# A two-layer vision tower on one core: second layer's first norm in groups of 3, 4, 3 tiles, one-pass ranks, constant products in TensorE's gaps

## The edit

In the second layer's first norm (number 2) the groups hold tiles (9, 0, 1), (2, 3, 4, 5) and (6, 7, 8) instead of (9, 0, 1, 2, 3), (4, 5, 6, 7) and (8). The two arrays of sums are loaded in pieces of 2, 4 and 3 tiles, one by SyncE's queue and one by ScalarE's. The first chunk's QKV products, in banks 0 and 1, stand ahead of the second and third group's transposes. Ranks of "above the threshold" and "equal to it" are taken in one pass on TensorE instead of two passes and a separate count. The tables that say which expert a slot belongs to are computed behind the lists of token indices, and SyncE and ScalarE wait for them there. Products of constants (bf16, 128x512, result unused) stand in TensorE's stream in the last rounds of the search, ahead of and between the index products, and ahead of the first layer's experts.

```diff
-GROUPS = [[(NT - 1, 0, 1, 2, 3), (4, 5, 6, 7), (8,)], [(0, 1, 2, 3), (4, 5, 6, 7), (8, NT - 1)]]
+ROW_GROUPS = [(0, 1, 2, 3), (4, 5, 6, 7), (8, NT - 1)]
+GROUPS = [[(NT - 1, 0, 1, 2, 3), (4, 5, 6, 7), (8,)], ROW_GROUPS, [(NT - 1, 0, 1), (2, 3, 4, 5), (6, 7, 8)], ROW_GROUPS]
+JOINS = [(0, 2), (2, 6), (6, 9)]
+IMAGES_OF = {0: (0, 14, 28, B), 2: (0, 7, 21, B)}
+T_SHIFT = [0, 0, 256, 0]
 ORDER = [[i for g in groups for i in g] for groups in GROUPS]
-GEND = [[5, 9, 10], [4, 8, 10]]
+GEND = [[sum(map(len, groups[:g + 1])) for g in range(3)] for groups in GROUPS]
...
-        sel = sb("sel", [128, NT, E], bf16)
-        eqm = sb("eqm", [128, NT, E], bf16)
+        marks = sb("marks", [128, 2, NT, E], bf16)
+        sel, eqm = marks[:, 0, :, :], marks[:, 1, :, :]
         ev = [sb(f"ev{i}", [128, E]) for i in range(3)]
+        ties = sb("ties", [128, 4 * E])
+        need = sb("need", [128, 1])
...
+        QKV1_BANKS = [(0, 1), (4, 5)]
...
+        def load_sums(eng, k, dst):
+
+            for r in range(RING):
+                eng.wait_ge(L[0][f"scat{r}"], 16 * ((TILES[0] + RING - 1 - r) // RING))
+            eng.dma_start(dst[0:B, NT - 1, :], y_rows[k][NPT:TOK, :]).then_inc(s["ld_y_cls"], 16)
+            for g, (n0, n1) in enumerate(JOINS):
+                eng.dma_start(dst[:, n0:n1, :], y_rows[k][128 * n0:128 * n1, :].rearrange("(n p) w -> p n w", p=128)
+                              ).then_inc(s[f"ld_y_{g}"], 16)
...
-                sp.wait_ge(a["idx_ready"], 1)
+                sp.wait_ge(a["idx_ready"], 3)
...
-                    for r in range(RING):
-                        sp.wait_ge(a[f"scat{r}"], 16 * ((TILES[0] + RING - 1 - r) // RING))
-                    for k, dst in ((0, H), (1, XN)):
-                        sp.dma_start(dst[0:B, NT - 1, :], y_rows[k][NPT:TOK, :]).then_inc(s["ld_y_cls"], 16)
-                    for g in range(3):
-                        for k, dst in ((0, H), (1, XN)):
-                            sp.dma_start(dst[:, 4 * g:min(4 * g + 4, NT - 1), :],
-                                         y_rows[k][512 * g:min(512 * g + 512, NPT), :].rearrange("(n p) w -> p n w", p=128)
-                                         ).then_inc(s[f"ld_y_{g}"], 16)
+                    load_sums(sp, 0, H)
...
-                pool.wait_ge(a["idx_ready"], 2)
+                pool.wait_ge(a["idx_ready"], 1)
...
+                        o = 128 * i + T_SHIFT[n]
+                        last = pe.transpose(T[:, m, o:o + ROWS[i]], XN[0:ROWS[i], i, CK * m:CK * (m + 1)],
...
-            def ranks(src, l, n):
-
-
-                pe.wait_ge(l["sel_ready"], n)
-                m = src[:, :, :].rearrange("p n e -> p (n e)")
-                R, T9 = PS[:, 2, 0:NT * E], E * (NT - 1)
+            def ranks(l, ms):
+
+                pe.wait_ge(l["sel_ready"], 1)
+                m = marks[:, 0:ms, :, :].rearrange("p m n e -> p m (n e)")
+                R = PS[:, 2, 0:ms * NT * E].rearrange("p (m n) -> p m n", m=ms)
+                C = PS[:, 3, 0:ms * E].rearrange("p (m n) -> p m n", m=ms)
+                T9 = E * (NT - 1)
 
                 def add(o, lhsT, rhs):
                     pe.matmul(o, lhsT, rhs, start=False, stop=True, skip_group_check=True)
                 pe.matmul(R, orders[:, O_TRI:O_TRI + 128], m, start=True, stop=True, skip_group_check=True)
                 for k in range(1, NT - 1):
-                    add(R[:, E * k:T9], orders[:, O_ONE:O_ONE + 128], m[:, 0:T9 - E * k])
+                    add(R[:, :, E * k:T9], orders[:, O_ONE:O_ONE + 128], m[:, :, 0:T9 - E * k])
                 for k in range(NT - 1):
-                    add(R[:, E * k:E * (k + 1)], orders[:, O_CP + 128 * k:O_CP + 128 * (k + 1)], m[:, T9:T9 + E])
+                    add(R[:, :, E * k:E * (k + 1)], orders[:, O_CP + 128 * k:O_CP + 128 * (k + 1)], m[:, :, T9:T9 + E])
                 for k in range(NT - 1):
-                    add(R[0:B, T9:T9 + E], orders[:, O_PC + B * k:O_PC + B * (k + 1)], m[:, E * k:E * (k + 1)])
+                    add(R[0:B, :, T9:T9 + E], orders[:, O_PC + B * k:O_PC + B * (k + 1)], m[:, :, E * k:E * (k + 1)])
                 for k in range(NT):
-                    last = pe.matmul(PS[:, 3, 0:E], orders[:, O_ONE:O_ONE + 128], m[:, E * k:E * (k + 1)],
+                    last = pe.matmul(C, orders[:, O_ONE:O_ONE + 128], m[:, :, E * k:E * (k + 1)],
                                      start=(k == 0), stop=(k == NT - 1))
                 last.then_inc(l["rank_done"], 1)
+
+            def spare(n):
+
+                for _ in range(n):
+                    pe.matmul(PS[:, 7, :], identb[:, :], orders[:, 0:512], start=True, stop=True, skip_group_check=True)
 
             def search(l):
                 if l is L[0]:
                     pe.wait_ge(s["ld_orders"], 16)
-                for r in range(SR + 1):
+                for r in range(SR):
                     pe.wait_ge(l["cnt_ready"], r + 1)
-                    if SW <= r < SR:
+                    if r >= SW:
                         pe.matmul(PS[:, 1, 0:128 // GP], gcnt[:, 0:1].broadcast_to([128, 128]), group_of[:, :], start=True, stop=True
                                   ).then_inc(l["tot_ready"], 1)
+                        spare(4)
...
+                        spare(2 if u else 12)
...
-            ranks(eqm, l, 1)
-            ranks(sel, l, 2)
+            ranks(l, 2)
             slot_lists(0, l)
+            spare(14)
             all_experts(0, l)
...
-            for g in range(3):
-                transposes(2, g)
...
-                    pe.wait_ge(s["evac_a"], EVAC_BASE[3])
-                    pe.wait_ge(s["evac_d"], EVAC_BASE[3])
-                for bank, ms, done, used in ((4, QV_TILES, "qv_done", "qv_evac"), (5, KV_TILES, "kv_done", "kv_evac")):
-                    if c >= 1:
+                if c < 2:
+                    pe.wait_ge(s["evac_a"], EVAC_BASE[3] if c else EVAC_BASE[2] + 2)
+                    pe.wait_ge(s["evac_d"], EVAC_BASE[3] if c else EVAC_BASE[2] + 2)
+                qv, kv = QKV1_BANKS[c > 0]
+                for bank, ms, done, used in ((qv, QV_TILES, "qv_done", "qv_evac"), (kv, KV_TILES, "kv_done", "kv_evac")):
+                    if c >= 2:
...
+            transposes(2, 0)
             chunk_qkv(0)
+            transposes(2, 1)
+            transposes(2, 2)
+            chunk_qkv(1)
             value_rows(0).then_inc(l["v_done"], 1)
-            chunk_qkv(1)
             scores1(0)
...
-                act.wait_ge(l["idx_ready"], 1)
+                act.wait_ge(l["idx_ready"], 3)
                 for i in range(TILES[a]):
                     hidden(i, i % 2)
 
             experts(0, l)
 
-            evacuate(2, (0, 1, 2))
+            load_sums(act, 1, XN)
+            evacuate(2, (0,))
...
             take_qv(0)
+            evacuate(2, (1, 2))
+            take_qv(1)
             act.wait_ge(l["v_done"], 1)
             take_values(0)
-            take_qv(1)
...
-                t = slice(4 * g, min(4 * g + 4, NT - 1))
+                t = slice(*JOINS[g])
...
-                then(dve.tensor_scalar(gtmp[1][:], gtmp[0][:], tf, None, ALU.is_gt))
-                then(dve.memset(cnt[:], 0.0))
-                dve.tensor_reduce(cnt[:, 0:1], gtmp[1][:], AX.XY, ALU.add).then_inc(l["cnt_ready"], 1)
-                dve.tensor_scalar(eqm[:], gtmp[0][:], tf, None, ALU.is_equal).then_inc(l["sel_ready"], 1)
-                dve.wait_ge(l["tot_ready"], SR + 1)
-                then(dve.tensor_scalar(ms[:], PS[:, 1, 0:1], -1.0, float(TOPK), ALU.mult, ALU.add))
+                step(dve.tensor_scalar(sel, gtmp[0][:], tf, None, ALU.is_gt))
+                step(dve.tensor_scalar(eqm, gtmp[0][:], tf, None, ALU.is_equal))
+                settle()
+                dve.nop().then_inc(l["sel_ready"], 1)
+
                 dve.wait_ge(l["rank_done"], 1)
-                then(dve.tensor_copy(ev[0][:], PS[:, 3, 0:E]))
-                then(dve.tensor_tensor_scan(ev[1][:], numbers[:, N_ONE:N_ONE + E], ev[0][:], 0.0, ALU.mult, ALU.add))
-                then(dve.tensor_tensor(ev[2][:], ev[1][:], ev[0][:], ALU.subtract))
-                then(dve.tensor_tensor(gtmp[2][:], PS[:, 2, 0:NT * E].rearrange("p (n e) -> p n e", e=E),
-                                       ev[2][:, :].unsqueeze(1).broadcast_to([128, NT, E]), ALU.add))
-                dve.wait_ge(l["sel_ready"], 1)
-                then(dve.scalar_tensor_tensor(gtmp[2][:], gtmp[2][:], ms[:], eqm[:], ALU.is_lt, ALU.mult))
-                then(dve.tensor_tensor(sel[:], gtmp[2][:], gtmp[1][:], ALU.add))
-                dve.tensor_tensor(gates[:], gtmp[0][:], sel[:], ALU.mult).then_inc(l["gates_ready"], 1)
-                dve.memset(ms[:], 0.0).then_inc(l["sel_ready"], 1)
+                above, tied, base, room = (ties[:, E * k:E * (k + 1)] for k in range(4))
+                then(dve.tensor_copy(ties[:, 0:2 * E], PS[:, 3, 0:2 * E]))
+                step(dve.tensor_reduce(need[:], above, AX.X, ALU.add))
```

(117 more changed lines are left out.)

## The computation

```python
# h: [32 images, 37 tokens, 192], B*N = 1184 tokens
h = concat(cls_tok, patches @ W_proj + b_proj)
h = h + attn0(layernorm(h))      # quantized, integer softmax
h = h + ffn0(layernorm(h))
h = h + attn1(layernorm(h))      # causal, 12 heads, relative keys
h = h + ffn1(layernorm(h))

# ffn0: of all (expert, token) pairs the 2 * 1184 with the largest score
scores = softmax(xf @ gate_weight.T).T
vals, idx = top_k(scores.reshape(-1), 2 * S)      # ties: lowest index first
gate = zeros(E * S).at[idx].add(vals).reshape(E, S)
y = einsum('es,esd->sd', gate, mlp_e(xf))         # 8 experts, 192 -> 768 -> 192

# ffn1: each token to its argmax expert, times the probability
```

## Baseline

| what | value |
|---|---|
| median of 3 executions | 586.67 us (583.18 to 595.16) |
| the profiled execution, its time | 587.79 us |
| its span | 586.0 us |
| TensorE busy | 435.5 us, 74% |
| VectorE busy | 287.1 us, 49% |
| ScalarE busy | 189.7 us, 32% |
| GpSimd busy | 181.2 us, 31% |
| chain that ended last | PE 53%, DVE 17%, issue 14%, DMA 6%, POOL 3%, ACT 3% |
| mean granted TensorE clock | 0.782 |

### Its profile

How to read it: one execution, slowest core, us unless ns; L and a number is a source line. 1 busy time by engine, 2 the same in 40 slices (tenths; PEclk the granted TensorE clock), 3 DMA queues, 4 the chain that set the end, 5 groups by cost and what they waited for, 6 DMA issues and landing times.

```text
span 586.0 us, 12035 instructions
## 1 busy us (share of the span) xinstructions
PE 435.5 (74%) x3953; PEld 387.4 (66%) x3953; DVE 287.1 (49%) x1002; ACT 189.7 (32%) x498; POOL 181.2 (31%) x173
## 2 busy tenths in 40 slices
PE   6878974247322389999999708999997735999992
PEld 6865644126222278989999607999986634888992
DVE  3576769995667722322223253655454653222321
ACT  0244678651002333333433203233251101333330
POOL 3011011221002744555553414444411103344321
PEclk9996575555555579999999958888766656999998
DMA  8600004004200037887874380000000323598360
GB/s 299 203 6 9 9 4 167 2 1 125 80 0 5 12 83 197 221 223 199 222 203 102 63 290 1 1 3 1 1 3 0 112 71 81 168 295 278 116 200 19
DMA packets 35469, 59.72 MB, mean 102 GB/s; under 512 B 12432, under 2 KB 24896, under 8 KB 35296
## 3 DMA queue, kind: packets, MB, share of 16 engines
q1 hardware_dynamic: 28208, 48.48, 25.9%
q0 software_dynamic: 6896, 10.31, 9.1%
q10 hardware_dynamic: 320, 0.38, 0.2%
HBM read 49.81 MB, written 8.89 MB: 100 GB/s over the span
## 4 chain that ended last, share of the span: by engine, by line
PE 53%; DVE 17%; issue 14%; DMA 6%; POOL 3%; ACT 3%; SPq 1%; ACTq 0%; DVEq 0%; POOLq 0%
PE psum L816 12%; PE psum L801 9%; PE psum L806 6%; PE psum L864 5%; PE psum L710 4%; DMA W<-in_f_w 3%; PE psum L731 3%; PE psum L527 2%; PE psum L914 2%; PE psum L545 2%; POOL S L438 2%; DVE R L1615 1%; DVE XN L1274 1%; PE psum L794 1%; DVE R L1520 1%
## 5 line engine op out<-in xcount | busy, mean ns | idle before, releaser
L1095 ACT ACTIVATE R<-psum,later 128x128 f32<-128x128 f32 x258 | 71.3, 376 | 121.6 <-PE psum L806 121.5
L816 PE MATMUL psum<-W,R 128*128 128x192 f32 x516 | 94.8, 334 | 3.6 <-ACT R L1095 3.0
L816 PEld LDWEIGHTS psum<-W,R 128*128 128x128 f32 x516 | 82.7, 190 | 9.0 <-ACT R L1095 3.7
L1663 DVE TENSOR_TENSOR OB<-psum,R 128x192 f32<-128x192 f32 x43 | 15.4, 358 | 138.2 <-PE psum L816 138.2
L801 PE MATMUL psum<-XTG,W 128*128 128x128 f32 x516 | 68.0, 283 | 2.9 <-DMA W<-in_f_w 2.8
L801 PEld LDWEIGHTS psum<-XTG,W 128*128 128x128 f32 x516 | 63.6, 198 | 4.7 <-DMA W<-in_f_w 4.5
L472 POOL DMA_INDIRECT y_rows<-OB,sidx x26 | 41.3, 1589 | 57.4 <-DVE OB L1665 57.0
L458 POOL DMA_INDIRECT R<-x_rows,gidx x43 | 42.2, 982 | 47.1 <-DVE sidx L1627 28.6
L566 PE MATMUL psum<-XT,awp 96*96 96x296 f32 (+1 forms) x120 | 39.6, 490 | 4.1 <-ACT R L961 1.5
L806 PE MATMUL psum<-XTG,W 64*128 64x128 f32 x516 | 41.1, 292 | 0.0
L806 PEld LDWEIGHTS psum<-XTG,W 64*128 64x128 f32 x516 | 32.7, 190 | 5.3 <-issue 0.2
(11 more groups left out here) (242 smaller groups left out, 765.9 us busy)
## 6 DMA issues: line engine op xcount, KB each, us to landing
W<-in_f_w SPq DMA_DIRECT2D x57, 576.0 KB, 4.7
x_rows<-XN SPq DMA_DIRECT2D x2, 864.0 KB, 4.4
R<-in_patches SPq DMA_DIRECT2D x2, 768.0 KB, 8.5
R<-in_f_b SPq DMA_DIRECT2D x2, 768.0 KB, 6.2
awp<-in_a_wp SPq DMA_DIRECT2D x2, 576.0 KB, 14.1
R<-in_patches SPq DMA_DIRECT2D x1, 1152.0 KB, 13.6
y_rows<-zero SPq DMA_DIRECT2D x1, 864.0 KB, 17.3
y_rows<-H SPq DMA_DIRECT2D x1, 864.0 KB, 5.6
```

Of the source, the lines that this page charges most:

```text
L816: last = pe.matmul(PS[:, 6 + j, 0:D], HT[j][:, f, :], W2[j][:, f, :], start=(f == 0), stop=(f == FT - 1))
L1095: act.activation(HT[j][:, f, :], PS[:, 2 + 2 * j + f % 2, 128 * (f // 2):128 * (f // 2 + 1)], func, bias=bias[:, e, f:f + 1], scale=1.0).t ...
```

## Forecast, written ahead of the run

The prediction took a serial chain, not throughput, to bound the kernel around the change. Ranks 2, tables 3.5, constants 2.5 and boundary 2.5 sum to 10.5 us off 586.67, so 576 us, range 570 to 582.

## Measured

Run time went down by 0.59%.

| | before | after |
|---|---|---|
| median of 20 executions, us | 586.29 (580.2 to 601.97) | 584.07 (575.79 to 589.21) |
| ratio, 95% interval | | 0.9941 (0.9914 to 0.9968) |
| profiled execution: span, us | 586.0 | 581.3 |
| TensorE busy, us | 435.5 | 443.9 |
| VectorE busy, us | 287.1 | 286.5 |

The change makes the kernel faster by 0.59% of 586.29 us, 3.5 us (1.9 to 5.0).

The account below looks back on a forecast made before the run.

Parts of the forecast that it names:

- the ranks: Router, first rank pass to first expert-table operation, 5.6 us: one-pass ranks would save about 2 us.
- the tables of both layers: Router: expert tables moved behind the gather indices, hidden by the gather's flight, would save 3.5 us for both layers.
- The step on the constants: Search to first expert tile: constants in TensorE's gaps would lift the clock before that tile, saving 2.5 us, nothing for the search.
- The step on the layer boundary: Layer boundary: smaller first load on two queues, fewer tiles before the first scaling and shorter transposes would save 2.5 us net.
- The strongest way to slower: Search to first transposes: clock stays 0.50, filling products outlast gaps, about 590 us; slower by over 2% given 0.03.

Follow-up runs that it names:

- The boundary's part alone: Kernel before the change with only the new tile groups, sums on two queues and first chunk ahead of the other transposes: ratio 0.9939, median 587.04 us beside 589.48.
- the router's part: Kernel before the change with only one-pass ranks and expert tables moved behind the lists of indices: ratio 0.996, median 586.57 us beside 589.48.

## Review

### Why the prediction was wrong

It said 576 us, 10.5 us off, with a range of 570 to 582 us; measured were 584.07 us and a gain of 3.5 us (1.9 to 5.0). The direction was right; two of its four terms brought almost nothing.

The main cause of the measured gain, as far as the stages show it, is the router's shortened chain. With one-pass ranks and the moved expert tables alone, the stretch from the threshold's end to the first index table fell from 10.1 to 7.25 us, and from the second layer's softmax to its first gather from 14.7 to 13.0 us: 4.6 us in the stages. In time that kernel's ratio was 0.996 (0.992 to 1.0), a gain that is just not proved. The prediction had 2 us for the ranks and 3.5 us for the tables of both layers. The tables came as forecast: their 1.8 us (183.03 to 184.81 us in the profile before) left the first layer's chain, and the second layer gained 1.7. The ranks were over-sized by 0.9 us: they gave the other 1.1, as the one pass, on two sets of marks, took 1.06 us instead of 0.83 there, and VectorE's operations between it and the slots 2.4 us (172.40 to 174.79 us in the changed kernel's profile), where between the two passes 1.7 us had stood.

The step on the constants failed. The prediction gave them 2.5 us, from the first expert tile at the high clock, and nothing for or against elsewhere. The mechanism is real: the first twelve products took 1.50 us instead of 2.57, and the search, 26.7 us before, took 25.6 us with them, as its totals need 0.40 us instead of 0.61. But the prediction priced only the gaps of the search and not the constants among the index products. The first twelve of those stand behind the wait for the index tables. TensorE idles 10.2 us ahead of that wait, but behind it a set of VectorE's one-hot rows is ready every 0.86 us (50 rows in 8.56 us, ten sets), and the twelve take 4.9 us; then each set waits for a pair. The stretch from the first one-hot row to the last index product grew from 9.2 to 11.5 us; with those constants left out it was 9.1, and the first tile was as fast. And the lift itself isn't sure: in two other kernels with all constants the first tile's twelve products took 2.71 and 2.79 us. From VectorE's first operation on the router's logits to the end of that tile's up products, kernels with all constants took 58.1, 58.9 and 59.3 us, and two without any (one of them with the old boundary) 59.1 and 59.1: 0.3 us on average, against 2.5. With only the constants among the index products left out it was 55.5 us, 3.6 us less than without any, in one profile: there the misplaced ones had eaten the gain.

The Trainium skill, page "TensorE: Matmul & The Clock Gate", section "What's actually happening", says that the throttled state is the default and activity releases it; the trace agrees: from 150 to 176 us the granted clock was 0.50 without constants and 0.76 with them.

The step on the layer boundary failed too. The prediction had it 2.5 us shorter; from the last scatter landed to the first scores it was 26.1 and 27.0 us with the old boundary, and 28.2, 26.8, 26.9 and 26.7 us with the new one. So no kernel with the new one is more than 0.3 us ahead of one with the old. Two things ate what smaller groups and the second queue save. First, the two arrays of sums used to stand in one queue ahead of the next layer's expert weights. On ScalarE's queue the second array meets the weights: its last piece of 288 KB took 10.4 us to land (8.8 to 9.1 in three more kernels with this boundary), and with the weights held back until the sums were there 6.7 and 7.2 us in two kernels. The one of these with the same order had its first chunk 1.9 us earlier than the changed kernel, but only 0.4 to 0.6 us earlier than those three. Second, the first chunk's products now follow an idle TensorE with only six transposes ahead of them: 6.1 us at a granted clock of 0.52 instead of 3.2 us behind twenty transposes (5.2 to 6.2 us in the other four with this order). Nor does it end there: the third chunk's products, behind the first scores, took 6.02 us in the changed kernel and 3.08 before, though from the first scores to the second router the two profiles then differ by 0.3 us only. With the weights held back and all transposes first again, the first scores started 24.6 us after the scatter, 1.5 us less than 26.1: what small pieces on two queues can bring; with the first chunk ahead, 26.3. So the order costs 1.7 us and the meeting of the queues 0.4 to 1.9. The prediction counted the first load's 4.24 us and not the last load's way past the weights, and it took the products of the chunk at their old price.

The Trainium skill, page "DMA: Bandwidth & Descriptors", section "Issuing engines are not separate DMA queues", says that transfers begun by different engines run on the same 16 DMA engines and interleave, and that starting them from several saves only the time of issuing. The trace agrees: the issue of the sums took 1.9 us on two queues and 3.9 us on one, and the weights behind them slowed the piece in the other queue (10.4 us, 6.7 with the weights held back) and hardly the one in their own (6.8 and 6.4).

The strongest way to slower, a clock that stays low while the constants push the search back, did not come: the clock rose in the search, and the rounds at the low clock were 2.24 us long, as before.

One thing stays open. The boundary's part alone was timed at 0.9939 (0.989 to 0.9988), though its stages gain nothing. The means of all its executions are 1.7 us apart, 586.98 beside 588.71, so part of this hangs on which executions are counted; but the times alone can't tell its gain from that of the router's part. And the 4.7 us between the spans of the two profiles are no evidence for the change: 4.5 us of them lie ahead of the first router, where no instruction was changed. Over the eight profiles that start lay between 144.8 and 151.0 us.

### What to carry to other kernels

A product that only keeps TensorE busy must stand ahead of the wait that its gap belongs to; behind the wait, what doesn't fit into the next gap is work on the chain. (The twelve ahead of that wait, in the 10.2 us gap, were not tried.) Before you move a load to a second queue, ask what stood behind it in the first: it loses its place ahead of those transfers. And before you put products ahead of other TensorE work, ask which clock they will find: the work that is moved behind them may be what raised it.

### What was unexpected of the hardware

A stage that no change touches moved more than the change. The first router started between 144.8 and 151.0 us in eight profiles. In the three where the granted clock from 30 to 60 us was 0.78 or 0.79 it began at 149.3 us or later; in the five with 0.89 there, at 147.3 us or earlier. Here are that window of the kernel before and that of the changed one:

```profile
30.00:60.00 30.00, 24.94 (x147) 17.76 (x146) 19.65 (x46) 14.77 (x26) 4.01 (x4) 0.79 0.06 7
```

```profile
30.00:60.00 30.00, 24.88 (x169) 18.03 (x167) 21.65 (x49) 16.32 (x29) 4.01 (x4) 0.89 0.07 7
```

The second layer's attention varied likewise: from its first scores to the router it took 104.8 to 108.7 us in seven of the eight profiles, with the same work in each, and 114.1 in the one with the weights held back. What sets the moment at which the clock falls there wasn't looked for.
